# Pair adds of attention moved from VectorE to GpSimd, and the last stage split into separate loops

## The chip, the cores and the metric

One Trainium2 chip, all 8 NeuronCores. The batch has 8 elements; each core works one of them by itself, with its own copy of the weights. The metric is the device time of the slowest core, in microseconds.

## The reference

One layer on x of shape (8, 2048, 1024). Everything below is per batch element.

```python
xn = layernorm(x)                                   # no affine
s = LN(attn(xn) @ Wo + bo) * gamma + beta           # 16 heads of 64, causal
nodes = {-1: xn}
for c in range(6):                                  # six nodes, 8 heads of 128, not causal
    q = ew[c,0] * (nodes[in_q] @ We[eq] + be[eq])
    k = ew[c,1] * (nodes[in_k] @ We[ek] + be[ek])
    v = ew[c,2] * (nodes[in_v] @ We[ev] + be[ev])
    nodes[c] = act_w[c] * mha(q, k, v, Wq[c], Wk[c], Wv[c], Wo[c]) + q
g = silu(LN(nodes[5]) * ln_g + ln_b)
out = x + s * g
```

## The kernel before

The recording class `Prog` writes five instruction streams by hand, one for each engine; each runs strictly in the order in which `P.op` was called, and waits only for the semaphores that an operation names. SyncE's stream ("sync", SP in the profile) issues nearly all DMAs.

Activations lie in four large SBUF slots in bf16, weights in two buffers `wbuf`. `load_W` (L344) brings a 1024x1024 f32 matrix in eight pieces of 512 KB through two staging tiles `wstage`; a cast on GpSimd (L358) turns each piece into bf16. The casts take their places in GpSimd's stream where `load_W` is called.

First comes the layer norm of x, then the six nodes, then the 16-head attention "L0", its output projection to y, and the last stage. A node makes its projections, and then for each of 8 heads: q and k of the head into `qbuf` and `kbuf` (L869, evicted by L880), a bound for the softmax by sums of squares and their row maxima on VectorE (`emit_negM`, L491, L499, L508, L515), and two calls of `attention_qtile` (L548), each for 1024 queries against 16 key chunks of 128. At the last head (h == 7) the next two weights are requested between the head's q/k and its attention, so their sixteen casts stand there.

In `attention_qtile` a key chunk's scores are two matmuls of 512 columns (L564) into one of two PSUM tiles; ScalarE writes the exponentials into one of four tiles `attb` (L675). The six nodes use the pair mode: `pair_a` (L602) multiplies the first chunk's exponentials with v (L610), then adds the second chunk's onto the first's tile (L615). `pair_b` then sums the added tile over the keys with a column of ones (L625) and multiplies the second chunk's exponentials with v (L634). `pair_b` is held back until the scores of the next chunk have been issued. So per pair TensorE runs L610, L564, L625, L634, L564, and L625 waits for the add. The first chunk's tile is free for the next exponential when L625 has read it. There are 6 x 8 x 2 x 8 = 768 pairs. The L0 attention is causal and doesn't use the pair mode.

```python
            t_pr = P.op("vector", lambda v, a0=a0, a1=a1: v.tensor_tensor(
                attb[a0][:, 0:PW], attb[a0][:, 0:PW], attb[a1][:, 0:PW],
                ALU.add), waits=[r0, r1, t_av0], inc="tDVE")
```

The last stage (from L1020): `build_gam` broadcasts two parameter rows over the partitions, by a small DMA, a matmul with ones and a copy (L1026, L1030, L1034), once for gamma and beta and once for ln_g and ln_b. Then a loop over 16 token tiles of 128: `ln_tile` (L1041, work from L1042 to L1085) for y, `ln_tile` for node 5, the Silu on ScalarE (L1126), the load of x (L1130), the product and the sum (L1133, L1136) and the store (L1140). The transposed loads of the tile two steps ahead (L1106, L1111) are issued in each step; there are two `attb` tiles for each of the two layer norms. `ln_tile` calls Ln and Exp on ScalarE (L1068, L1071) for the reciprocal root.

Of the kernel before, what the change touches and what calls it, by code (L numbers as in the profile page):

```python
# [94 lines left out]
def build_nc(T=2048, debug=False):  # L95
    TC = T // 128
# [925 lines left out]

    def build_gam(i0, i1, ready, dst_fn, wgate=()):
        toks = []
        for j, i in enumerate((i0, i1)):
            tr = P.op(trq, lambda g, i=i: g.dma_start(  # L1026
                out=lrow[0:1, 0:1024], in_=W[vps[4 + i]].ap()[None, :]),
                waits=pser() + list(ready) + toks, inc="P", inc_n=16)
            for h2 in range(2):
# [8 lines left out]
                toks.append(te)
        return toks

    def ln_tile(dst_slot, eps, g0, g1, tc, ab, psb, q0, tk):  # L1041
        t1 = P.op("vector", lambda v, ab=ab, q0=q0: v.reduce_sum(  # L1042
            stat[:, q0:q0 + 1], attb[ab][:, 0:1024], axis=AX.X),
            waits=[tk], inc="tDVE")
        t4 = P.op("vector", lambda v, ab=ab, q0=q0, psb=psb:
                  v.scalar_tensor_tensor(
            ps[psb][:, 0:1024], attb[ab][:, 0:1024], 1.0,
            attb[ab][:, 0:1024], ALU.mult, ALU.mult,
            accum_out=stat[:, q0 + 1:q0 + 2]),
            waits=[tk, ps_last[psb]], inc="tDVE")  # L1050
        ps_last[psb] = t4
        tm = P.op("vector", lambda v, q0=q0: v.tensor_scalar(
            stat[:, q0:q0 + 1], stat[:, q0:q0 + 1], 1.0 / D, None,
            ALU.mult), waits=[t1], inc="tDVE")
        tq = P.op("vector", lambda v, q0=q0: v.tensor_tensor(
            stat[:, q0 + 2:q0 + 3], stat[:, q0:q0 + 1],
            stat[:, q0:q0 + 1], ALU.mult), waits=[tm], inc="tDVE")
        tv = P.op("vector", lambda v, q0=q0: v.tensor_scalar(
            stat[:, q0 + 1:q0 + 2], stat[:, q0 + 1:q0 + 2], 1.0 / D,
            None, ALU.mult), waits=[t4], inc="tDVE")  # L1060
        tv = P.op("vector", lambda v, q0=q0: v.tensor_tensor(
            stat[:, q0 + 1:q0 + 2], stat[:, q0 + 1:q0 + 2],
            stat[:, q0 + 2:q0 + 3], ALU.subtract),
            waits=[tv, tq], inc="tDVE")
        tv = P.op("vector", lambda v, q0=q0, eps=eps: v.tensor_scalar(
            stat[:, q0 + 1:q0 + 2], stat[:, q0 + 1:q0 + 2], 1.0, eps,
            ALU.mult, ALU.add), waits=[tv], inc="tDVE")
        t6 = P.op("scalar", lambda s, q0=q0: s.activation(  # L1068
            stat[:, q0 + 2:q0 + 3], stat[:, q0 + 1:q0 + 2], AF.Ln),
            waits=[tv], inc="tACT")  # L1070
        t7 = P.op("scalar", lambda s, q0=q0: s.activation(  # L1071
            stat[:, q0 + 1:q0 + 2], stat[:, q0 + 2:q0 + 3], AF.Exp,
            scale=-0.5), waits=[t6], inc="tACT")
        t7 = P.op("vector", lambda v, q0=q0: v.tensor_tensor(
            stat[:, q0 + 3:q0 + 4], stat[:, q0:q0 + 1],
            stat[:, q0 + 1:q0 + 2], ALU.mult), waits=[t7], inc="tDVE")
        t8 = P.op("vector", lambda v, ab=ab, q0=q0: v.tensor_scalar(
            attb[ab][:, 0:1024], attb[ab][:, 0:1024],
            stat[:, q0 + 1:q0 + 2], stat[:, q0 + 3:q0 + 4],
            ALU.mult, ALU.subtract), waits=[t7], inc="tDVE")  # L1080
        t9 = P.op("vector", lambda v, ab=ab, g0=g0: v.tensor_tensor(
            attb[ab][:, 0:1024], attb[ab][:, 0:1024], g0,
            ALU.mult), waits=[t8], inc="tDVE")
        t10 = P.op("vector", lambda v, ab=ab, g1=g1, ds=dst_slot, tc=tc:
                   v.tensor_tensor(  # L1085
            tchunk(ds, tc), attb[ab][:, 0:1024], g1,
            ALU.add), waits=[t9], inc="tDVE")
        attb_free[ab] = [t10]
        slot_written(dst_slot, tc % max(KC, TC), t10)
        return t10  # L1090
# [4 lines left out]
    gam_g = build_gam(2, 3, list(n5_spills) + gam_s, lambda j, h2: gamT2[
        :, j * 1024 + h2 * 512: j * 1024 + (h2 + 1) * 512],
        wgate=[wstage_free[0]])
    fio_free[2] = gam_g[-1]

    tkS, tkG = {}, {}  # L1100

    def issue_T(tc):
        if tc >= TC:
            return
        b = tc % 2
        tkS[tc] = P.op(trq, lambda g, tc=tc, b=b: g.dma_start(  # L1106
            out=attb[b][:, 0:1024], in_=y_sp.ap()[:, tc * 128:(tc + 1) * 128],
            transpose=True),
            waits=list(y_spills) + attb_free[b] + gam_s,
            inc=f"T{b}", inc_n=16)  # L1110
        tkG[tc] = P.op(trq, lambda g, tc=tc, b=b: g.dma_start(  # L1111
            out=attb[2 + b][:, 0:1024],
            in_=n5_sp.ap()[:, tc * 128:(tc + 1) * 128], transpose=True),
            waits=list(n5_spills) + attb_free[2 + b] + gam_g,
            inc=f"T{2 + b}", inc_n=16)
# [4 lines left out]
    for tc in range(TC):  # L1120
        b = tc % 2
        s_tok = ln_tile(Dv, 1e-5, gamT[:, 0:1024], gamT[:, 1024:2048],
                        tc, b, b, b * 4, tkS.pop(tc))
        g_tok = ln_tile(B, 1e-6, gamT2[:, 0:1024], gamT2[:, 1024:2048],
                        tc, 2 + b, 2 + b, 8 + b * 4, tkG.pop(tc))
        gs_tok = P.op("scalar", lambda s, tc=tc: s.activation(  # L1126
            tchunk(B, tc), tchunk(B, tc), AF.Silu), waits=[g_tok],
            inc="tACT")
        issue_T(tc + 2)
# [56 lines left out]
```

How the kernel before makes its waits and increments, by code:

```python
                def emit(eng):  # L70
                    for it in items:
                        if it[0] == "w":
                            eng.wait_ge(sems[it[1]], it[2])
                        else:
                            ins = it[1](eng)
                            if it[2] is not None:
                                ins.then_inc(sems[it[2]], it[3])
```

## Time and profile before

| | us |
|---|---|
| timed runs | 7867.5 and 8212.3, median 8039.9 |
| profiled execution | 7864.3 |
| its span, slowest core | 7862.8 |
| its cores | 7803.7 to 7862.8 |
| busy: TensorE matmul, ScalarE, VectorE, GpSimd | 5842.4, 2776.4, 2199.2, 364.4 |
| mean granted TensorE clock | 0.84 of 2.4 GHz |

The profile is of one execution, on the slowest core. PE is TensorE's matmuls, PEld its weight loads, DVE VectorE, ACT ScalarE, POOL GpSimd, SP the DMA-issuing SyncE. A number behind L is a line of the kernel. A chain row follows the work that ended last back through whatever released each step.

### The profile page before, as it was taken

What the parts mean: (1) busy time and instruction counts of PE and PEld (TensorE: products, weight loads), DVE (VectorE), ACT (ScalarE), POOL (GpSimd) and SP (SyncE); (2) the same over time, 40 slices, a digit from 0 to 9 for tenths busy, and PEclk for the clock granted to TensorE, in tenths of its full rate; (3) what the DMA queues carried; (4) which work ended last, traced back from release to release, by engine and by line L of the source; (5) the groups of instructions that cost most, each with busy time, mean ns of one, the idle gap of its engine ahead of it and who ended that gap; (6) DMA issues with size and microseconds to landing.
All of it is one profiled execution on the core that took longest, in us unless ns stands there. A gap on an engine that the chain in (4) does not pass through costs nothing.

```text
span 7862.8 us, 62389 instructions; the slowest of 8 cores (7803.7 to 7862.8 us)
## 1 busy us (share of the span) xinstructions
PE 5842.4 (74%) x21827; PEld 1917.2 (24%) x21827; DVE 2199.2 (28%) x3068; ACT 2776.4 (35%) x2642; POOL 364.4 (5%) x354
## 2 busy tenths in 40 slices
PE   0677797777987779877798777987777777877920
PEld 0222233222432223322233222332222311111200
DVE  3133321333113332133321333213332122222145
ACT  0155432544225442254421554315542133333312
POOL 0100011000010000100001000110001000000000
PEclk9988898888998989989899888998898865555655
DMA  2300032001420004200032000220004100000022
GB/s 74 103 1 0 6 102 64 0 1 33 113 70 0 1 27 113 75 0 1 19 91 85 0 1 9 93 92 1 0 1 107 38 0 0 0 0 0 11 66 74
DMA packets 204569, 289.39 MB, mean 37 GB/s; under 512 B 141576, under 2 KB 141800, under 8 KB 204268
## 3 DMA queue, kind: packets, MB, share of 16 engines
q1 hardware_dynamic: 204236, 285.39, 12.5%
q8 instruction: 187, 3.06, 0.2%
q14 instruction: 114, 0.93, 0.0%
q0 software_dynamic: 32, 0.00, 0.0%
HBM read 218.24 MB, written 33.55 MB: 32 GB/s over the span
## 4 chain that ended last, share of the span: by engine, by line
PE 67%; DVE 18%; issue 6%; ACT 4%; DMA 4%; SPq 1%; DVEq 1%; POOL 0%; ACTq 0%; POOLq 0%
PE ps L384 17%; PE ps L564 9%; PE ps L869 8%; DVE attb L615 6%; PE ps L625 6%; PE ps L634 5%; PE ps L447 5%; PE ps L610 5%; DVE stat L515 4%; PE ps L595 3%; PE ps L586 3%; PE ps L508 3%; DVE attb L499 2%; DMA fio<-x 2%; ACT attb L675 1%
## 5 line engine op out<-in xcount | busy, mean ns | idle before, releaser
L675 ACT ACTIVATE attb<-ps,negM,scal 128x1024 bf16<-128x1024 f32 x1536 | 1767.3, 1199 | 1927.9 <-DVE negM L531 1436.4
L384 PE MATMUL ps<-slot,wbuf 128*128 128x512 bf16 x6144 | 1368.3, 384 | 226.8 <-POOL wbuf L358 200.0
L564 PE MATMUL ps<-qbuf,kbuf 128*128 128x512 bf16 x3072 | 1026.8, 425 | 175.0 <-ACT attb L675 152.2
L615 DVE TENSOR_TENSOR attb<-attb 128x1024 bf16<-128x1024 bf16 x768 | 535.0, 697 | 1783.1 <-PE ps L610 1766.2
L384 PEld LDWEIGHTS ps<-slot,wbuf 128*128 128x128 bf16 x6144 | 604.7, 99 | 976.0 <-issue 267.5
L869 PE MATMUL ps<-slot,wbuf 128*128 128x512 bf16 x3072 | 691.8, 384 | 85.7 <-POOL wbuf L358 85.7
L625 PE MATMUL ps<-attb,ones_bf 128*1 128x512 bf16 x1536 | 475.4, 391 | 359.0 <-DVE attb L615 352.8
L508 PE MATMUL ps<-attb,ones_sq 128*128 128x512 bf16 (+1 forms) x512 | 237.1, 561 | 610.0 <-DVE attb L499 608.7
L358 POOL CAST wbuf<-wstage 128x1024 bf16<-128x1024 f32 x344 | 362.7, 1058 | 5762.7 <-DVE kbuf L880 3654.2
L675 ACT ACTIVATE attb<-ps,negM 128x1024 bf16<-128x1024 f32 (+7 forms) x384 | 328.2, 863 | 660.6 <-PE ps L564 658.3
L610 PE MATMUL ps<-attb,slot 128*128 128x512 bf16 x1536 | 494.6, 406 | 16.9 <-DVE slot L737 16.9
L634 PE MATMUL ps<-attb,slot 128*128 128x512 bf16 x1536 | 482.1, 397 | 0.0
L564 PEld LDWEIGHTS ps<-qbuf,kbuf 128*128 128x128 bf16 x3072 | 278.7, 104 | 789.6 <-issue 630.4
L447 PE MATMUL ps<-wbuf,slot 128*128 128x512 bf16 x1792 | 394.6, 382 | 44.4 <-POOL wbuf L358 43.4
L515 DVE TENSOR_REDUCE stat<-ps 128x1 f32<-128x1024 f32 x256 | 313.5, 1225 | 391.3 <-PE ps L508 391.3
L869 PEld LDWEIGHTS ps<-slot,wbuf 128*128 128x128 bf16 x3072 | 299.6, 99 | 467.2 <-issue 123.3
L407 ACT ACTIVATE slot<-ps,beT 128x1024 bf16<-128x1024 f32 x120 | 133.7, 1114 | 701.9 <-PE ps L384 701.9
L564 PE MATMUL ps<-slot 64*128 64x512 bf16 x768 | 359.8, 577 | 16.8 <-ACT attb L675 16.6
L415 DVE TENSOR_SCALAR slot<-ps,beT 128x1024 bf16<-128x1024 f32 x120 | 154.0, 1284 | 722.9 <-PE ps L384 722.9
L880 DVE CAST qbuf<-ps 128x1024 bf16<-128x1024 f32 x96 | 117.5, 1224 | 679.1 <-PE ps L869 679.1
L595 PE MATMUL ps<-attb,slot 128*64 128x512 bf16 (+3 forms) x656 | 291.4, 525 | 0.0
L586 PE MATMUL ps<-attb,ones_bf 128*1 128x512 bf16 (+3 forms) x656 | 280.7, 510 | 2.8 <-DVE attb L686 2.8
(105 smaller groups left out, 2571.2 us busy)
## 6 DMA issues: line engine op xcount, KB each, us to landing
wstage<-fWe SPq DMA_DIRECT2D x120, 512.0 KB, 4.3
wstage<-fWv SPq DMA_DIRECT2D x48, 512.0 KB, 4.2
wstage<-fWq SPq DMA_DIRECT2D x48, 512.0 KB, 4.3
wstage<-fWk SPq DMA_DIRECT2D x48, 512.0 KB, 4.3
wstage<-fWo SPq DMA_DIRECT2D x48, 512.0 KB, 4.2
slot<-n_sp SPq DMA_DIRECT2D x40, 512.0 KB, 9.2
fio<-x SPq DMA_DIRECT2D x32, 512.0 KB, 4.1
n_sp<-slot SPq DMA_DIRECT2D x32, 512.0 KB, 2.6
```

What stands on the lines that cost most here:

```text
L384: t.matmul(ps[pb][:, sg * SEG:(sg + 1) * SEG], wtile(ws, kc, do * 128, 128), fchunk(ss, kc, th * TW + sg * SEG, SEG), start=(kc == 0), sto ...
L447: pb=pb, ws=wslot, ss=src_slot: t.matmul(ps[pb][:, half * 512:(half + 1) * 512], fchunk(ss, kc, tc * 128, 128), wtile(ws, kc, half * 512, ...
L515: t_mx = P.op("vector", lambda v, dst=dst: v.reduce_max(stat[:, dst:dst + 1], ps[3][:, 0:NH], axis=AX.X), waits=[t_nm], inc="tDVE")
L564: t_s = P.op("tensor", lambda t, kc=kc, sg=sg, pb=pb: t.matmul(ps[pb][:, sg * PSEG:(sg + 1) * PSEG], kf_tile_fn(kc), q_rhs_fn(sg * PSEG, P ...
L586: l_first=l_first, l_last=l_last: t.matmul(ps[3][0:1, o:o + w], ones_bf[:, 0:1], attb[ab][:, o:o + w], start=l_first, stop=l_last),
L595: av_stop=av_stop: t.matmul(ps[2][obase:obase + dh, o:o + w], v_tile_fn(kc), attb[ab][:, o:o + w], start=av_first, stop=av_stop, tile_posi ...
L610: first=(j0 == 0): t.matmul(ps[2][obase:obase + dh, o:o + w], v_tile_fn(kc0), attb[a0][:, o:o + w], start=first, stop=False, tile_position ...
L615: t_pr = P.op("vector", lambda v, a0=a0, a1=a1: v.tensor_tensor(attb[a0][:, 0:PW], attb[a0][:, 0:PW], attb[a1][:, 0:PW], ALU.add), waits=[ ...
L625: t.matmul(ps[3][0:1, o:o + w], ones_bf[:, 0:1], attb[a0][:, o:o + w], start=first, stop=last),
L634: last=(j1 == n_kc - 1): t.matmul(ps[2][obase:obase + dh, o:o + w], v_tile_fn(kc1), attb[a1][:, o:o + w], start=False, stop=last, tile_pos ...
L675: off=off: s.activation(attb[ab][:, off:PW], ps[pb][:, off:PW], AF.Exp, bias=negM[:, nc_:nc_ + 1], scale=scale_col),
L869: src_sl=src_sl: t.matmul(ps[pb][:, sg * SEG:(sg + 1) * SEG], wtile(wsl, kc, h * 128, 128), fchunk(src_sl, kc, th * TW2 + sg * SEG, SEG), ...
```

## The change

There are two edits. The first puts the pair add (L615) on GpSimd, with the same operands and the same waits. The second rewrites the last stage: all sixteen y tiles are normalised, then the second pair of parameter rows is broadcast, then all sixteen node-5 tiles are normalised, then all sixteen Silus, and then come product, sum, load and store for each tile. Both loops use `attb` 0 and 1 and the PSUM tiles 0 and 1, and both pairs of rows use `gamT`; a tile's transposed load is issued at the head of its own step and waits for the tile two steps before.

```diff
-            t_pr = P.op("vector", lambda v, a0=a0, a1=a1: v.tensor_tensor(
+            t_pr = P.op("gpsimd", lambda v, a0=a0, a1=a1: v.tensor_tensor(
                 attb[a0][:, 0:PW], attb[a0][:, 0:PW], attb[a1][:, 0:PW],
-                ALU.add), waits=[r0, r1, t_av0], inc="tDVE")
+                ALU.add), waits=[r0, r1, t_av0], inc="tPOOL")
...
-    def ln_tile(dst_slot, eps, g0, g1, tc, ab, psb, q0, tk):
...
+    def ln_apply_loop(dst_slot, src_sp, src_ready, eps, gam_toks):
+        toks = []
+        for tc in range(TC):
+            b = tc % 2
+            tk = P.op(trq, lambda g, tc=tc, b=b, a=src_sp: g.dma_start(
+                out=attb[b][:, 0:1024], in_=a.ap()[:, tc * 128:(tc + 1) * 128],
+                transpose=True),
+                waits=list(src_ready) + attb_free[b], inc=f"T{b}", inc_n=16)
...
-    gam_s = build_gam(0, 1, y_spills, lambda j, h2: gamT[
-        :, j * 1024 + h2 * 512: j * 1024 + (h2 + 1) * 512])
-    gam_g = build_gam(2, 3, list(n5_spills) + gam_s, lambda j, h2: gamT2[
...
+    gam_s = build_gam(0, 1, y_spills)
+    s_toks = ln_apply_loop(Dv, y_sp, y_spills, 1e-5, gam_s)
+    gam_g = build_gam(2, 3, s_toks)
+    g_toks = ln_apply_loop(B, n5_sp, n5_spills, 1e-6, gam_g)
+    gs_toks = []
+    for tc in range(TC):
+        gs_toks.append(P.op("scalar", lambda s, tc=tc: s.activation(
+            tchunk(B, tc), tchunk(B, tc), AF.Silu), waits=[g_toks[tc]],
+            inc="tACT"))
```

The normalisation's own operations are the same. Where instructions stand is shown in three places.

GpSimd's stream, from the first weight cast through the second node, where before 328 casts stand in one row (L358 casts weights; L615 is the pair add; x is how many in a row):

```order
+L358 CAST wbuf<-wstage 128x1024 x32
+L615 TENSOR_TENSOR attb<-attb 128x1024 x112
+L358 CAST wbuf<-wstage 128x1024 x16
+L615 TENSOR_TENSOR attb<-attb 128x1024 x16
+L358 CAST wbuf<-wstage 128x1024 x32
+L615 TENSOR_TENSOR attb<-attb 128x1024 x112
+L358 CAST wbuf<-wstage 128x1024 x16
+L615 TENSOR_TENSOR attb<-attb 128x1024 x16
```

A node's first seven heads have their 112 adds between the casts of its own weights and the sixteen casts of the next ones; the eighth head's sixteen adds stand behind those sixteen casts.

VectorE's stream before, around one head's two attention calls (L732 and L737 finish a call's output, L880 evicts the next head's q and k):

```order
L531 TENSOR_SCALAR negM<-stat,scal 128x1
L615 TENSOR_TENSOR attb<-attb 128x1024 x8
L732 CAST wb_sb<-ps 128x1024
L737 TENSOR_TENSOR slot<-ps,wb_sb 128x1024
L615 TENSOR_TENSOR attb<-attb 128x1024 x8
L880 CAST qbuf<-ps 128x1024 x2
```

And the same place after the change:

```order
L531 TENSOR_SCALAR negM<-stat,scal 128x1
L732 CAST wb_sb<-ps 128x1024
L737 TENSOR_TENSOR slot<-ps,wb_sb 128x1024
L880 CAST qbuf<-ps 128x1024 x2
```

The adds are gone from VectorE and nothing else moved there.

SyncE's DMA stream in the last stage before, from its last broadcast (y_sp and n_sp are the spilled y and node 5):

```order
L1026 DMA fio<-fln_b 1x1024
L1106 DMA_TRANSPOSE attb<-y_sp 128x1024
L1111 DMA_TRANSPOSE attb<-n_sp 128x1024
L1106 DMA_TRANSPOSE attb<-y_sp 128x1024
L1111 DMA_TRANSPOSE attb<-n_sp 128x1024
L1106 DMA_TRANSPOSE attb<-y_sp 128x1024
L1111 DMA_TRANSPOSE attb<-n_sp 128x1024
L1130 DMA fio<-x 128x1024
L1140 DMA out<-fio 128x1024
```

And after:

```order
L1024 DMA fio<-agamma 1x1024
L1024 DMA fio<-abeta 1x1024
L1043 DMA_TRANSPOSE attb<-y_sp 128x1024 x16
L1024 DMA fio<-fln_g 1x1024
L1024 DMA fio<-fln_b 1x1024
L1043 DMA_TRANSPOSE attb<-n_sp 128x1024 x16
L1112 DMA fio<-x 128x1024
L1122 DMA out<-fio 128x1024
L1112 DMA fio<-x 128x1024
L1122 DMA out<-fio 128x1024
```

The transposed loads now stand in two blocks, with the second pair of parameter rows between them, and the load of x for the next tile stands behind the store of the one before.

## Rows read from the trace of the kernel before

**Rows 1.** The page's chain that ended last: by engine, then by line.
```profile
PE 67%; DVE 18%; issue 6%; ACT 4%; DMA 4%; SPq 1%; DVEq 1%; POOL 0%; ACTq 0%; POOLq 0%
PE ps L384 17%; PE ps L564 9%; PE ps L869 8%; DVE attb L615 6%; PE ps L625 6%; PE ps L634 5%; PE ps L447 5%; PE ps L610 5%; DVE stat L515 4%; PE ps L595 3%; PE ps L586 3%; PE ps L508 3%; DVE attb L499 2%; DMA fio<-x 2%; ACT attb L675 1%
```

**Rows 2.** Costliest groups of the page: the add, the ones-row matmul, the cast.
```profile
L615 DVE TENSOR_TENSOR attb<-attb 128x1024 bf16<-128x1024 bf16 x768 | 535.0, 697 | 1783.1 <-PE ps L610 1766.2
...
L625 PE MATMUL ps<-attb,ones_bf 128*1 128x512 bf16 x1536 | 475.4, 391 | 359.0 <-DVE attb L615 352.8
...
L358 POOL CAST wbuf<-wstage 128x1024 bf16<-128x1024 f32 x344 | 362.7, 1058 | 5762.7 <-DVE kbuf L880 3654.2
```

**Rows 3.** Timeline of one steady pair: start, us, engine, line, out<-in, [idle before <-releaser].
```profile
573.00 0.69 DVE L615 TENSOR_TENSOR attb<-attb 128x1024 bf16<-128x1024 bf16 x1 [2.25 <-PE ps L610]
...
573.83 0.59 PE L625 MATMUL ps<-attb,ones_bf 128*1 128x512 bf16 x2 [0.31 <-DVE attb L615]
...
574.80 0.59 PE L564 MATMUL ps<-qbuf,kbuf 128*128 128x512 bf16 x2
...
575.23 0.59 PE L610 MATMUL ps<-attb,slot 128*128 128x512 bf16 x2
...
575.87 0.59 PE L564 MATMUL ps<-qbuf,kbuf 128*128 128x512 bf16 x2
575.93 0.69 DVE L615 TENSOR_TENSOR attb<-attb 128x1024 bf16<-128x1024 bf16 x1 [2.25 <-PE ps L610]
```

**Rows 4.** Timeline where TensorE waits for a GpSimd cast, 232 to 237 us.
```profile
232.36 1.04 POOL L358 CAST wbuf<-wstage 128x1024 bf16<-128x1024 f32 x1 [1.70 <-DMA wstage<-fWe]
...
233.76 3.57 PE L384 MATMUL ps<-slot,wbuf 128*128 128x512 bf16 x8 [200.04 <-POOL wbuf L358]
```

**Rows 5.** Timelines of GpSimd, 970 to 1018 us, and VectorE, 993 to 995 us.
```profile
974.81 2.35 POOL L358 CAST wbuf<-wstage 128x1024 bf16<-128x1024 f32 x2 [606.82 <-DVE kbuf L880]
...
1015.96 1.04 POOL L358 CAST wbuf<-wstage 128x1024 bf16<-128x1024 f32 x1 [1.42 <-DMA wstage<-fWe]
...
993.73 1.22 DVE L615 TENSOR_TENSOR attb<-attb 128x1024 bf16<-128x1024 bf16 x1 [4.36 <-PE ps L610]
```

**Rows 6.** Windows (length, busy (x) of PE, PEld, DVE, ACT, POOL, PEclk): maxima, steady, L0.
```profile
460.00:480.00 20.00, 8.73 (x28) 2.44 (x26) 10.39 (x14) 1.72 (x2) 0.00 (x0) 0.66 0.00 0
572.00:584.00 12.00, 10.59 (x43) 3.08 (x41) 2.77 (x4) 9.45 (x9) 0.00 (x0) 1.00 0.00 1
6300.00:6400.00 100.00, 80.42 (x205) 14.47 (x205) 26.93 (x54) 35.97 (x42) 0.00 (x0) 0.62 0.00 0
```

**Rows 7.** Timeline at the start of a head's attention: its first two adds.
```profile
566.38 0.69 DVE L615 TENSOR_TENSOR attb<-attb 128x1024 bf16<-128x1024 bf16 x1 [4.02 <-PE ps L610]
...
570.06 0.69 DVE L615 TENSOR_TENSOR attb<-attb 128x1024 bf16<-128x1024 bf16 x1 [2.98 <-PE ps L610]
```

**Rows 8.** Timeline of the tail: a broadcast, layer norms' starts, load, add, store.
```profile
7513.42 0.22 SPq L1026 DMA_DIRECT2D fio<-fln_g  x1
...
7528.61 1.21 DVE L1042 TENSOR_REDUCE stat<-attb 128x1 f32<-128x1024 bf16 x1
...
7534.98 1.21 DVE L1042 TENSOR_REDUCE stat<-attb 128x1 f32<-128x1024 bf16 x1
...
7710.56 0.56 SPq L1130 DMA_DIRECT2D fio<-x  x1
...
7714.85 1.23 DVE L1136 TENSOR_TENSOR fio<-fio 128x1024 f32<-128x1024 f32 x1 [1.73 <-DMA fio<-x]
...
7716.14 0.34 SPq L1140 DMA_DIRECT2D out<-fio  x1
```

**Rows 9.** Groups by line of the tail, 7480 to 7863 us: output add and Silu.
```profile
L1136 DVE TENSOR_TENSOR fio<-fio 128x1024 f32<-128x1024 f32 x16 | 19.6, 1226 | 28.3 <-DMA fio<-x 28.1
...
L1126 ACT ACTIVATE slot<-slot 128x1024 bf16<-128x1024 bf16 x16 | 16.9, 1056 | 0.2
```

**Rows 10.** DMA issues of the tail: x count, KB each, us to landing.
```profile
out<-fio SPq DMA_DIRECT2D x16, 512.0 KB, 2.6
```

More of the change, by code:

```diff
@@ L1019, in build_nc, with build_gam @@
     wbuf_free[wo_b].append(t_y)
-    gamT2 = wstage[0].ap().bitcast(BF16)
-    def build_gam(i0, i1, ready, dst_fn, wgate=()):
+    def build_gam(i0, i1, ready):
         toks = []
@@ L1029, in build_gam @@
             for h2 in range(2):
-                tm = P.op("tensor", lambda t, h2=h2: t.matmul(
+                tm = P.op("tensor", lambda t, j=j, h2=h2: t.matmul(
                     ps[3][:, h2 * 512:(h2 + 1) * 512], ones_f32r[0:1, :],
@@ L1034, in build_gam @@
                 te = P.op("vector", lambda v, j=j, h2=h2: v.tensor_copy(
-                    dst_fn(j, h2), ps[3][:, h2 * 512:(h2 + 1) * 512]),
-                    waits=[tm] + list(wgate), inc="tDVE")
+                    gamT[:, j * 1024 + h2 * 512: j * 1024 + (h2 + 1) * 512],
+                    ps[3][:, h2 * 512:(h2 + 1) * 512]), waits=[tm], inc="tDVE")
                 ps_last[3] = te
@@ L1039, in build_gam @@
         return toks
-    def ln_tile(dst_slot, eps, g0, g1, tc, ab, psb, q0, tk):
[L1042 to L1090, printed above, removed]
@@ L1092, in build_nc @@
-    fio_free[2] = ps_last[2]
-    gam_s = build_gam(0, 1, y_spills, lambda j, h2: gamT[
-        :, j * 1024 + h2 * 512: j * 1024 + (h2 + 1) * 512])
-    gam_g = build_gam(2, 3, list(n5_spills) + gam_s, lambda j, h2: gamT2[
[L1096 to L1115, printed above, removed]
@@ L1117, in build_nc @@
-    issue_T(0)
-    issue_T(1)
+    def ln_apply_loop(dst_slot, src_sp, src_ready, eps, gam_toks):
[6 more added lines that the diff above has]
+                waits=list(src_ready) + attb_free[b], inc=f"T{b}", inc_n=16)
+            q0 = 8 + b * 4
+            t1 = P.op("vector", lambda v, b=b, q0=q0: v.reduce_sum(
+                stat[:, q0:q0 + 1], attb[b][:, 0:1024], axis=AX.X),
+                waits=[tk] + list(gam_toks), inc="tDVE")
+            t4 = P.op("vector", lambda v, b=b, q0=q0: v.scalar_tensor_tensor(
+                ps[b][:, 0:1024], attb[b][:, 0:1024], 1.0,
+                attb[b][:, 0:1024], ALU.mult, ALU.mult,
+                accum_out=stat[:, q0 + 1:q0 + 2]),
+                waits=[tk, ps_last[b]], inc="tDVE")
+            ps_last[b] = t4
+            tm = P.op("vector", lambda v, q0=q0: v.tensor_scalar(
+                stat[:, q0:q0 + 1], stat[:, q0:q0 + 1], 1.0 / D, None,
+                ALU.mult), waits=[t1], inc="tDVE")
+            tq = P.op("vector", lambda v, q0=q0: v.tensor_tensor(
+                stat[:, q0 + 2:q0 + 3], stat[:, q0:q0 + 1],
+                stat[:, q0:q0 + 1], ALU.mult), waits=[tm], inc="tDVE")
+            tv = P.op("vector", lambda v, q0=q0: v.tensor_scalar(
+                stat[:, q0 + 1:q0 + 2], stat[:, q0 + 1:q0 + 2], 1.0 / D,
+                None, ALU.mult), waits=[t4], inc="tDVE")
+            tv = P.op("vector", lambda v, q0=q0: v.tensor_tensor(
+                stat[:, q0 + 1:q0 + 2], stat[:, q0 + 1:q0 + 2],
+                stat[:, q0 + 2:q0 + 3], ALU.subtract),
+                waits=[tv, tq], inc="tDVE")
+            tv = P.op("vector", lambda v, q0=q0, eps=eps: v.tensor_scalar(
+                stat[:, q0 + 1:q0 + 2], stat[:, q0 + 1:q0 + 2], 1.0, eps,
+                ALU.mult, ALU.add), waits=[tv], inc="tDVE")
+            t6 = P.op("scalar", lambda s, q0=q0: s.activation(
+                stat[:, q0 + 2:q0 + 3], stat[:, q0 + 1:q0 + 2], AF.Ln),
+                waits=[tv], inc="tACT")
+            t7 = P.op("scalar", lambda s, q0=q0: s.activation(
+                stat[:, q0 + 1:q0 + 2], stat[:, q0 + 2:q0 + 3], AF.Exp,
+                scale=-0.5), waits=[t6], inc="tACT")
+            t7 = P.op("vector", lambda v, q0=q0: v.tensor_tensor(
+                stat[:, q0 + 3:q0 + 4], stat[:, q0:q0 + 1],
+                stat[:, q0 + 1:q0 + 2], ALU.mult), waits=[t7], inc="tDVE")
+            t8 = P.op("vector", lambda v, b=b, q0=q0: v.tensor_scalar(
+                attb[b][:, 0:1024], attb[b][:, 0:1024],
+                stat[:, q0 + 1:q0 + 2], stat[:, q0 + 3:q0 + 4],
+                ALU.mult, ALU.subtract), waits=[t7], inc="tDVE")
+            t9 = P.op("vector", lambda v, b=b: v.tensor_tensor(
+                attb[b][:, 0:1024], attb[b][:, 0:1024], gamT[:, 0:1024],
+                ALU.mult), waits=[t8], inc="tDVE")
+            t10 = P.op("vector", lambda v, b=b, ds=dst_slot, tc=tc:
+                       v.tensor_tensor(
+                tchunk(ds, tc), attb[b][:, 0:1024], gamT[:, 1024:2048],
+                ALU.add), waits=[t9], inc="tDVE")
+            attb_free[b] = [t10]
+            slot_written(dst_slot, tc % max(KC, TC), t10)
+            toks.append(t10)
+        return toks
@@ L1121, in build_nc @@
         b = tc % 2
[L1122 to L1129, printed above, removed]
         tx = P.op(pln, lambda g, tc=tc, b=b: g.dma_start(
@@ L1134, in build_nc @@
             fio[2][:, :], tchunk(Dv, tc), tchunk(B, tc), ALU.mult),
-            waits=[s_tok, gs_tok, fio_free[2]], inc="tDVE")
+            waits=[s_toks[tc], gs_toks[tc], fio_free[2]], inc="tDVE")
         t2 = P.op("vector", lambda v, b=b: v.tensor_tensor(
```

## The prediction, made before the changed kernel ran

> **What bounds the kernel now.** I read the chain that ended last first: TensorE carries 67% of the span and VectorE 18%, and a single VectorE line, the pair add L615, is 6% of the span, far more than its weight as work [rows 1]. The costliest groups say why: 768 adds of 697 ns, and ahead of the ones-row matmul L625 TensorE stood idle for 352.8 us, nearly all of it for that add [rows 2]. GpSimd is almost empty, 344 weight casts in the whole span [rows 2].
>
> One steady pair in order of time settles it [rows 3]. The add starts at 573.00, takes 0.69, L625 starts at 573.83, 0.14 after its end; then come L625, L634, scores L564 and L610, two matmuls each, and the next add starts at 575.93, after L610's last. The period is 2.93 us: 0.69 for the add, 0.14 of hand-over, 2.10 of matmuls and hand-back. The scores group issued at 575.87 runs beside the add, which is why TensorE sees only part of it as idle; but the loop goes through the whole add. So the attention of the six nodes is a serial loop TensorE, add, TensorE, and every nanosecond more in the add is a nanosecond more in the span, 768 times over. ScalarE is not the bound there: it waits for the same L625 to get its buffer back.
>
> **The add itself.** 768 adds leave VectorE and stand in GpSimd's queue. The trace has no two-input GpSimd operation, so its time is bounded. Below, the one-input cast of the same 128x1024, 1.04 us [rows 4]: it moves 4 bytes in and 2 out per element, the add 2+2 in and 2 out, so if bytes decide, the add costs the same. In between, two operands fetched one after the other cost two passes, 2.08. Above, a third pass for the write, 3.12. I take two passes, 2.08: the cast is the only GpSimd row of this size, and an add asks it for one more operand per element. 
> The hand-over is dearer too. A cast that TensorE waited for ended at 233.40 and its matmul started at 233.76, 0.36 later [rows 4], against 0.14 behind VectorE: plus 0.22. Per pair that is 2.08 - 0.69 + 0.22 = 1.61 us, and 768 x 1.61 = 1236 us. With 1.04 it would be 0.57 and 438, with 3.12 2.65 and 2035. Nothing covers it: what ran beside the add, one scores group of 0.43, already does. VectorE has less to do, but nobody waits for it there except through this add.
>
> **The queue it is put into.** At a node's last head (h=7) sixteen casts of the next weights are queued ahead of that head's sixteen adds. They start when the head's k is evicted, 974.81, and are paced by their DMAs; the last ends at 1015.96 + 1.04 = 1017.00. The first add of that head ran on VectorE at 993.73 [rows 5]. In GpSimd's order it can't start before 1017.0: 23 us, and behind the waiting L625 stands all of TensorE's attention. Six nodes: 6 x 23 = 138 us. The other casts stand behind adds that are long finished, and cost nothing. In return, adds slowed by a cast beside them (1.22 instead of 0.69, the same row) go; a few microseconds, not counted.
>
> **The clock.** Two matmuls of a group take 0.43 us in the steady pair, at a granted clock of 1.00 (2.4 GHz) [rows 3, 6]; at 1.2 GHz a matmul takes 0.43, as the eight in 3.57 us show that follow a long idle stretch [rows 4]. A pair at the lower level costs four groups (the fifth runs beside the add) x 0.43 = 1.72 us more. The trace has one pair, at the start of a head, that ran partly so: 566.38 to 570.06, 3.68 instead of 2.93 [rows 7]. Does the longer gap lower the clock? In steady attention 43 matmuls in 12 us (3.6 a us) hold 1.00; the stage of the row maxima, 28 in 20 us (1.4 a us), has 0.66 [rows 6]. The new pair has ten matmuls in 2.93 + 1.61 = 4.54 us, 2.2 a us. A straight line between the two gives 0.78, so 44% of the time at the lower level, in which pairs last 6.26 us: (0.44/6.26) / (0.44/6.26 + 0.56/4.54) = 36% of the pairs. I take a third: 256 x 1.72 = 440 us. Ends: none, 0, and all, 768 x 1.72 = 1321. Last, the L0 stage has 2.05 matmuls a us and 0.62 [rows 6], but half of its scores' rows are idle, so it isn't the same load. The Trainium skill, "TensorE: Matmul & The Clock Gate", section on the HAM clock gate, says that the lower clock is the default and activity lifts it; the rows agree in direction (1.00 where TensorE is fed densely, 0.66 in the stage of the maxima). By it the sum would lie between those two ends.
>
> **The tail.** Before, each token tile does the s layer norm, the g one, the Silu and the output together. After, sixteen s tiles, then two broadcast rows, then sixteen g tiles, then sixteen Silus, then sixteen outputs. One layer norm takes 7534.98 - 7528.61 = 6.37 us of VectorE's order where no table load comes between [rows 8]. Both pairs of broadcasts still stand alone: before, the second pair ran 7513.42 to 7528.61, 15.2 us [rows 8]; it is moved, not saved. The transposed loads now have two buffers, but a tile of 6.37 us covers a load. ScalarE no longer alternates between Silu and Ln/Exp, so the table loads go; a Silu of 1056 ns is shorter than an output tile [rows 9]. The outputs lose their cover: on SP's queue the load of x for tile n+1 stands behind the store of tile n. From the add L1136 at 7714.85 the store issues 1.29 later at 7716.14, its issue is 0.34, and the load took 4.29 from issue to its add (7710.56 to 7714.85) [rows 8]: 5.92 a tile. Sum from 7513.42: 16 x 6.37 + 15.2 + 16 x 6.37 + about 1 for the first Silu + two operations of 1.23 + 15 x 5.92 + 2.6 for the last store [rows 9, 10] = 314. Before it was 7862.8 - 7513.4 = 349. The tail gains 35 us; if load and store together stretch a tile to 8 us, nothing.
>
> **Sum.** Against the profiled execution's own 7864.3 (span 7862.8, so 1.5 outside): + 1236 + 138 + 440 - 35 = 9643. The two timed runs are 7867.5 and 8212.3, median 8040; I forecast against the execution that I read, and a run like the longer one would end some 4% higher.
>
> **The rivals.**
> *The clock holds.* The matmuls of a pair still come in one burst, and 2.2 a us may be enough. For it: 1.00 is kept over the whole steady stretch [rows 6]. Against it: the idle part of a pair grows from some 0.8 to 2.4 us. Time: 9643 - 440 = 9203.
> *The clock is lost for good.* L0's 0.62 at nearly the same count speaks for it, the half rows there against. Time: 9643 - 440 + 1321 = 10524.
> *One pass.* The add takes 1.04 because bytes decide. The period is 3.50, 2.9 matmuls a us, clock kept: 7864 + 438 + 138 - 35 = 8405.
> *Not slower.* GpSimd packs two 16-bit elements a step as VectorE does (697 ns against 1226 [rows 2, 9]), so the add takes half of the cast, 0.52. Then 0.05 x 768 = 38, and 7864 + 38 + 138 - 35 = 8005, plus 1.8%. It decides below 0.55 us an add; nothing on GpSimd in the trace is that fast at this size, and the queue term alone eats most of the room.
> **How the numbers follow.** Forecast with part of the clock lost 0.55; clock holds 0.17; clock lost 0.13; one pass 0.10; not slower 0.02; the rest, 0.03, is an add of three passes (above 10400). The likeliest is 9643, rounded 9640. The range takes in the clock cases mostly: 9080 to 10350, below "the clock holds" and short of "lost for good"; some 2 in 10 stay outside. Within 2% of before is about what a measurement of this kernel can tell from no change: faster 0.01, same 0.02, slower 0.97.
>
> **What would show it.** The page should list L615 on GpSimd x768 with a mean of 2.1 to 2.3 us; L625's idle time should rise from 353 to some 1500 us; in each node's last head the first add should stand behind the sixteenth cast, some 43 us after the first; the steady pair should last 4.5 us at clock 1.00 and 6.3 at 0.50; PEclk in the attention slices should drop from 9 to 7 or 8; the tail should be 315 us from the first broadcasts' end. I am wrong if GpSimd's mean lies near 1.0, if the pairs don't lengthen by what the add does, or if the tail's change is larger than that of attention.

## The result and the profile after

| | before | after |
|---|---|---|
| median | 7866.0 us (10 runs) | 9682.0 us (11 runs) |
| ratio, 95% interval | | 1.227 [1.223, 1.231] |
| span of the profiled execution, slowest core | 7862.8 | 9661.3 |

The change makes the kernel 23% slower; the forecast was 9640. The spans differ by 1798.5 us. In some executions, of whatever kernel, four of the cores or all eight run at a lower clock and longer; the medians include these, the ratios leave them out, and where the profile below is of such an execution, cores 0 to 3 are read.

The page of the changed kernel, its clock by slices, the chain that ended last and three of the costliest groups:

```profile
PEclk9877788777797777987778977779777787555565
...
PE 60%; POOL 18%; DVE 9%; issue 5%; DMA 5%; ACT 2%; SPq 1%; DVEq 0%; POOLq 0%; ACTq 0%
POOL attb L615 17%; PE ps L384 14%; PE ps L564 9%; PE ps L869 7%; PE ps L634 6%; PE ps L625 6%; PE ps L610 6%; PE ps L447 4%; DVE stat L515 3%; PE ps L595 3%; PE ps L586 3%; PE ps L508 2%; DVE attb L499 2%; DMA fio<-x 1%; DMA wstage<-fWe 1%
...
L615 POOL TENSOR_TENSOR attb<-attb 128x1024 bf16<-128x1024 bf16 x768 | 1623.7, 2114 | 3915.4 <-PE ps L610 3902.2
L625 PE MATMUL ps<-attb,ones_bf 128*1 128x512 bf16 x1536 | 565.7, 457 | 1583.0 <-POOL attb L615 1583.0
...
L358 POOL CAST wbuf<-wstage 128x1024 bf16<-128x1024 f32 x344 | 360.1, 1051 | 2058.1 <-DMA wstage<-fWe 981.3
```

The pair add was 6% of the chain on VectorE [rows 1]; it is now 17% on GpSimd. It takes 2114 ns instead of 697 [rows 2], and TensorE's idle time ahead of L625 went from 353 to 1583 us, nearly the 1500 that the forecast named. The casts haven't changed. The clock digits of the attention slices are mostly 7.

A steady pair of the changed kernel in order of time, first at the upper clock, then across a change of clock:

```profile
642.47 2.12 POOL L615 TENSOR_TENSOR attb<-attb 128x1024 bf16<-128x1024 bf16 x1 [2.40 <-PE ps L610]
...
644.73 0.59 PE L625 MATMUL ps<-attb,ones_bf 128*1 128x512 bf16 x2 [1.77 <-POOL attb L615]
...
646.12 0.59 PE L610 MATMUL ps<-attb,slot 128*128 128x512 bf16 x2
...
646.76 0.59 PE L564 MATMUL ps<-qbuf,kbuf 128*128 128x512 bf16 x2
646.87 2.12 POOL L615 TENSOR_TENSOR attb<-attb 128x1024 bf16<-128x1024 bf16 x1 [2.28 <-PE ps L610]
...
649.12 0.79 PE L625 MATMUL ps<-attb,ones_bf 128*1 128x512 bf16 x2 [1.77 <-POOL attb L615]
...
650.67 1.06 PE L564 MATMUL ps<-qbuf,kbuf 128*128 128x512 bf16 x2
...
651.52 1.06 PE L610 MATMUL ps<-attb,slot 128*128 128x512 bf16 x2
...
652.73 2.11 POOL L615 TENSOR_TENSOR attb<-attb 128x1024 bf16<-128x1024 bf16 x1 [3.75 <-PE ps L610]
```

From add to add 646.87 - 642.47 = 4.40 us, where it was 2.93 [rows 3]. The add's end (642.47 + 2.12) is followed by L625 0.14 later, as behind VectorE. The next pair takes 5.86: L634 to L610 now last 1.03 to 1.06 a group in place of 0.59, which is TensorE at 1.2 GHz. The window from the first to the last add, a row with its length, the busy time (and count) of each engine and, third from the right, the granted clock; first of the changed kernel:

```profile
400.00:7800.00 7400.00, 5108.13 (x17535) 1689.61 (x17533) 1051.31 (x1119) 2250.37 (x1968) 1922.88 (x1055) 0.78 0.09 27
```

and of the kernel before:

```profile
400.00:5970.00 5570.00, 4429.57 (x17539) 1552.78 (x17540) 1584.48 (x1887) 2220.84 (x1970) 304.62 (x288) 0.90 0.12 37
```

0.78 where it was 0.90. Taken over all 672 intervals between adds of the same attention call, a pair lasts 5.09 us on the mean, and 46% of that time lies at the lower clock (44 to 46% on the eight cores), where the forecast had 44%. The 84 intervals wholly at the upper one last 4.40; the median of the 71 wholly at the lower one is 6.09, where the forecast had 6.26.

GpSimd at the last head of node 5:

```profile
7652.18 2.11 POOL L615 TENSOR_TENSOR attb<-attb 128x1024 bf16<-128x1024 bf16 x1 [2.71 <-PE ps L610]
7674.35 2.34 POOL L358 CAST wbuf<-wstage 128x1024 bf16<-128x1024 f32 x2 [20.06 <-DVE kbuf L880]
...
7712.30 1.04 POOL L358 CAST wbuf<-wstage 128x1024 bf16<-128x1024 f32 x1 [1.66 <-DMA wstage<-aWq]
7715.19 1.04 POOL L358 CAST wbuf<-wstage 128x1024 bf16<-128x1024 f32 x1 [1.85 <-DMA wstage<-aWq]
7716.19 2.12 POOL L615 TENSOR_TENSOR attb<-attb 128x1024 bf16<-128x1024 bf16 x1
```

The sixteen casts stand ahead of the first add, which starts as the last of them ends. From the start of one head's last add to that of the next head's first, 39.3 us go by on the mean at an ordinary head, and 63 to 64 at each of the six last heads: 24 us more. Before it was 37.1 against 35.7, so 23 of them come from the queue.

The last stage, with layer norms, and then the outputs:

```profile
9337.45 0.24 SPq L1024 DMA_DIRECT2D fio<-abeta  x1
...
9345.03 1.22 DVE L1048 TENSOR_REDUCE stat<-attb 128x1 f32<-128x1024 bf16 x1
...
9351.34 1.21 DVE L1048 TENSOR_REDUCE stat<-attb 128x1 f32<-128x1024 bf16 x1
...
9453.86 0.22 SPq L1024 DMA_DIRECT2D fio<-fln_b  x1
...
9461.56 1.22 DVE L1048 TENSOR_REDUCE stat<-attb 128x1 f32<-128x1024 bf16 x1
...
9561.23 1.28 ACT L1105 ACT_TABLE_LOAD   x1
...
9573.26 0.34 SPq L1122 DMA_DIRECT2D out<-fio  x1
...
9576.21 1.23 DVE L1115 TENSOR_TENSOR fio<-slot 128x1024 f32<-128x1024 bf16 x1 [3.03 <-DMA out<-fio]
9578.15 1.23 DVE L1118 TENSOR_TENSOR fio<-fio 128x1024 f32<-128x1024 f32 x1 [0.71 <-DMA fio<-x]
9579.45 0.34 SPq L1122 DMA_DIRECT2D out<-fio  x1
```

A layer norm is 6.31 us of VectorE (9351.34 - 9345.03), one table load is left for all Silus, and the output tile shown takes 6.2 us (9579.45 - 9573.26); the mean of all fifteen steps from store to store is 6.14. From the issue of the second parameter row's DMA (before 7505.78) the stage lasts 9661.3 - 9337.45 = 323.9 us; before it was 7862.8 - 7505.8 = 357.0. It gained 33 us.

### The profile page after: what moved, and what is told of

It reads as the page before. It is cut to its first block, busy times and chain, and to the rows that moved or that the text cites. A ratio compares the mean times of both kernels' runs of the same rounds, so it can differ in the third digit from the quotient of the medians.

```text
span 9661.3 us, 62523 instructions; the slowest of 8 cores (9597.8 to 9661.3 us)
## 1 busy us (share of the span) xinstructions
PE 6526.1 (68%) x21827; PEld 2054.4 (21%) x21827; DVE 1665.5 (17%) x2300; ACT 2767.5 (29%) x2612; POOL 1985.3 (21%) x1122
## 4 chain that ended last, share of the span: by engine, by line
PE 60%; POOL 18%; DVE 9%; issue 5%; DMA 5%; ACT 2%; SPq 1%; DVEq 0%; POOLq 0%; ACTq 0%
POOL attb L615 17%; PE ps L384 14%; PE ps L564 9%; PE ps L869 7%; PE ps L634 6%; PE ps L625 6%; PE ps L610 6%; PE ps L447 4%; DVE stat L515 3%; PE ps L595 3%; PE ps L586 3%; PE ps L508 2%; DVE attb L499 2%; DMA fio<-x 1%; DMA wstage<-fWe 1%
## 5 line engine op out<-in xcount | busy, mean ns | idle before, releaser
L675 ACT ACTIVATE attb<-ps,negM,scal 128x1024 bf16<-128x1024 f32 x1536 | 1798.5, 1201 | 3312.0 <-PE ps L625 1610.9
L615 POOL TENSOR_TENSOR attb<-attb 128x1024 bf16<-128x1024 bf16 x768 | 1623.7, 2114 | 3915.4 <-PE ps L610 3902.2
L625 PE MATMUL ps<-attb,ones_bf 128*1 128x512 bf16 x1536 | 565.7, 457 | 1583.0 <-POOL attb L615 1583.0
L384 PE MATMUL ps<-slot,wbuf 128*128 128x512 bf16 x6144 | 1366.9, 383 | 221.4 <-POOL wbuf L358 199.0
L564 PE MATMUL ps<-qbuf,kbuf 128*128 128x512 bf16 x3072 | 1301.7, 524 | 138.9 <-ACT attb L675 123.8
L869 PE MATMUL ps<-slot,wbuf 128*128 128x512 bf16 x3072 | 748.3, 406 | 83.9 <-POOL wbuf L358 83.9
L358 POOL CAST wbuf<-wstage 128x1024 bf16<-128x1024 f32 x344 | 360.1, 1051 | 2058.1 <-DMA wstage<-fWe 981.3
L610 PE MATMUL ps<-attb,slot 128*128 128x512 bf16 x1536 | 671.6, 532 | 35.6 <-DVE slot L737 35.6
L732 DVE CAST wb_sb<-ps 128x1024 bf16<-128x1024 f32 (+1 forms) x128 | 156.3, 1221 | 2808.4 <-PE ps L723 2808.4
L634 PE MATMUL ps<-attb,slot 128*128 128x512 bf16 x1536 | 635.4, 506 | 0.0
L564 PEld LDWEIGHTS ps<-qbuf,kbuf 128*128 128x128 bf16 x3072 | 354.2, 124 | 890.9 <-issue 806.2
L880 DVE CAST qbuf<-ps 128x1024 bf16<-128x1024 f32 x96 | 117.6, 1225 | 2422.2 <-PE ps L869 2422.2
L625 PEld LDWEIGHTS ps<-attb,ones_bf 128*1 128x1 bf16 x1536 | 87.2, 80 | 2103.8 <-issue 2103.8
L564 PE MATMUL ps<-slot 64*128 64x512 bf16 x768 | 360.2, 577 | 16.8 <-ACT attb L675 16.6
L710 ACT ACTIVATE fio<-ps 1x1024 f32<-1x1024 f32 x128 | 129.7, 1013 | 833.7 <-PE ps L625 721.3
```

What stands on the lines that cost most here:

```text
L358: tcast = P.op("gpsimd", lambda g, q=q, sb_=sb_, b=b: g.tensor_copy(wbuf[b][:, q * 1024:(q + 1) * 1024], wstage[sb_][:, :]), waits=[tld] + ...
L384: t.matmul(ps[pb][:, sg * SEG:(sg + 1) * SEG], wtile(ws, kc, do * 128, 128), fchunk(ss, kc, th * TW + sg * SEG, SEG), start=(kc == 0), sto ...
L564: t_s = P.op("tensor", lambda t, kc=kc, sg=sg, pb=pb: t.matmul(ps[pb][:, sg * PSEG:(sg + 1) * PSEG], kf_tile_fn(kc), q_rhs_fn(sg * PSEG, P ...
L610: first=(j0 == 0): t.matmul(ps[2][obase:obase + dh, o:o + w], v_tile_fn(kc0), attb[a0][:, o:o + w], start=first, stop=False, tile_position ...
L615: t_pr = P.op("gpsimd", lambda v, a0=a0, a1=a1: v.tensor_tensor(attb[a0][:, 0:PW], attb[a0][:, 0:PW], attb[a1][:, 0:PW], ALU.add), waits=[ ...
L625: t.matmul(ps[3][0:1, o:o + w], ones_bf[:, 0:1], attb[a0][:, o:o + w], start=first, stop=last),
```

## The experiments

Ratios are to the kernel before, run beside. Their times below are made with its 7866 us, as are those of after (9651 by its ratio).

**e1, the adds alone; e2, the last stage alone.** e1 is before with only this operation moved, and its semaphore with it:

```diff
-            t_pr = P.op("vector", lambda v, a0=a0, a1=a1: v.tensor_tensor(
+            t_pr = P.op("gpsimd", lambda v, a0=a0, a1=a1: v.tensor_tensor(
                 attb[a0][:, 0:PW], attb[a0][:, 0:PW], attb[a1][:, 0:PW],
-                ALU.add), waits=[r0, r1, t_av0], inc="tDVE")
+                ALU.add), waits=[r0, r1, t_av0], inc="tPOOL")
```

> Only the adds go to GpSimd; the last stage is that of before. If the two edits are independent and the new last stage is worth 33 us (349 before, 316 after, from the end of the first broadcasts to the end), this takes the changed kernel's 9682 plus 33: 9715 us, 1.235 of before. If the last stage gives nothing, 9682; if it costs, below that.

Measured: 1.230 [1.227, 1.234], 9677 us. That is 27 us above the changed kernel, with the interval's half width at 28 (and the changed kernel's own at 32), so in keeping with 33 and too coarse to say more.

e2 is after with that edit undone.

> Only the last stage is new; the adds stay on VectorE. By the same theory 7866 - 33 = 7833 us, ratio 0.996, with 31 table loads of ScalarE gone and 5.9 us for each output tile. Rival: the outputs have lost their cover and eat what the table loads give: 7866 or more.

Measured: 0.9945 [0.993, 0.996], 7823 us: 43 us gained, 29 to 57 by the interval. The last stage is a small gain, and the rival falls. The two edits are nearly independent: the whole loss is the add's.

**e3, the last head's adds on VectorE.** After, with

```diff
-            t_pr = P.op("gpsimd", lambda v, a0=a0, a1=a1: v.tensor_tensor(
+            t_pr = P.op("vector" if "h7" in P.tag else "gpsimd",
+                        lambda v, a0=a0, a1=a1: v.tensor_tensor(
...
-                ALU.add), waits=[r0, r1, t_av0], inc="tPOOL")
+                ALU.add), waits=[r0, r1, t_av0],
+                inc="tDVE" if "h7" in P.tag else "tPOOL")
```

> The changed kernel, but the sixteen adds of each node's last head (96 of 768) stay on VectorE. Queue theory: these adds no longer stand behind sixteen casts, so 6 x 23 = 137 us go, beside 96 x about 2.2 us for the shorter pairs: 9682 - 137 - 211 = 9334 us. Rival, that the place in the queue costs nothing because the head waits for its row maxima anyway: only the 211 go, 9471 us.

Measured: 1.184 [1.179, 1.189], 9310 us, 341 less than after. The queue theory said 348, the rival 211; the interval is 40 us to each side, some 50 with that of after, so the rival lies well outside. An eighth of the adds carried a fifth of the loss, since they also waited for casts.

**e4, TensorE's gap filled.** After, with the scores beside the add computed four times over:

```diff
-            for sg in range(NSEG_P):
+            reps = 4 if (pair_mode and j >= 4 and j % 2 == 0) else 1
+            for rr_ in range(reps):
+                for sg in range(NSEG_P):
...
```

> The changed kernel, but the scores group that stands beside each steady add is computed four times into the same PSUM tile (six more matmuls, 1.3 us at 2.4 GHz, inside the 2.25 us that TensorE waits). The output is unchanged. Clock theory: the gap in TensorE's work lowers the granted clock to 1.2 GHz about half of the time, which costs some 570 us in all; filled, the clock stays at 1.00 in steady attention and a pair lasts 4.40: 9682 - 500 = about 9180 us (9120 to 9280). Rival, that pairs last 5.09 instead of 4.40 for another reason (GpSimd against TensorE or ScalarE on SBUF): no gain, 9682 or more, and the clock's rise changes nothing.

Measured: 1.171 [1.165, 1.176], 9210 us: 440 us gained by adding 3456 matmuls, with an interval of 43 us to each side, some 55 with that of after. The same place of the timeline in e4:

```profile
640.95 1.89 PE L566 MATMUL ps<-qbuf,kbuf 128*128 128x512 bf16 x8
641.05 2.12 POOL L617 TENSOR_TENSOR attb<-attb 128x1024 bf16<-128x1024 bf16 x1 [2.29 <-PE ps L612]
...
643.31 0.59 PE L627 MATMUL ps<-attb,ones_bf 128*1 128x512 bf16 x2 [0.47 <-POOL attb L617]
...
643.83 0.60 PE L636 MATMUL ps<-attb,slot 128*128 128x512 bf16 x2
...
644.70 0.59 PE L612 MATMUL ps<-attb,slot 128*128 128x512 bf16 x2
645.45 2.12 POOL L617 TENSOR_TENSOR attb<-attb 128x1024 bf16<-128x1024 bf16 x1 [2.29 <-PE ps L612]
```

and its attention as a whole, as above:

```profile
400.00:7400.00 7000.00, 5431.21 (x21217) 1946.26 (x21216) 1058.21 (x1127) 2226.22 (x1976) 1922.96 (x1054) 0.87 0.10 30
```

The eight matmuls at 640.95 end before the add does, and the pair from 641.05 to 645.45 lasts the same 4.40 us. The mean of all 672 intervals fell from 5.09 to 4.50, and the share of their time at the lower clock from 46% to 12% (11 to 12% on the eight cores). GpSimd's add kept its duration, so it was TensorE's idling that cost the clock, and the rival falls.

**e6 and e9, the add split in halves.** e6 gives VectorE columns 0 to 511 and GpSimd 512 to 1023, both at once, with L625 waiting for both:

```diff
-            t_pr = P.op("gpsimd", lambda v, a0=a0, a1=a1: v.tensor_tensor(
-                attb[a0][:, 0:PW], attb[a0][:, 0:PW], attb[a1][:, 0:PW],
-                ALU.add), waits=[r0, r1, t_av0], inc="tPOOL")
+            t_p2 = P.op("gpsimd", lambda v, a0=a0, a1=a1: v.tensor_tensor(
+                attb[a0][:, 512:PW], attb[a0][:, 512:PW], attb[a1][:, 512:PW],
+                ALU.add), waits=[r0, r1, t_av0], inc="tPOOL")
+            t_pr = P.op("vector", lambda v, a0=a0, a1=a1: v.tensor_tensor(
+                attb[a0][:, 0:512], attb[a0][:, 0:512], attb[a1][:, 0:512],
+                ALU.add), waits=[r0, r1, t_av0], inc="tDVE")
...
-                        waits=[t_pr, t_on1] +
+                        waits=[t_pr, t_p2, t_on1] +
```

> The changed kernel with each add split: columns 0 to 511 on VectorE, 512 to 1023 on GpSimd at the same time. If GpSimd's time goes by the element, its half takes 1.06 to 1.1 us, a pair 2.94 - 0.69 + 1.1 = 3.35, the clock holds: 7866 - 33 + 137 + 768 x 0.42 = about 8290 us. If the two engines take turns at SBUF (0.39 + 1.06 one after the other) a pair is 3.7: about 8560. If GpSimd's 2.11 us is mostly a fixed start, the half is near 2 and the time near 9550.

Measured: 1.088 [1.086, 1.091], 8558 us, where taking turns said 8560. Two adds of e6, one steady pair apart:

```profile
641.29 0.42 DVE L618 TENSOR_TENSOR attb<-attb 128x512 bf16<-128x512 bf16 x1 [3.25 <-PE ps L610]
641.34 1.39 POOL L615 TENSOR_TENSOR attb<-attb 128x512 bf16<-128x512 bf16 x1 [2.29 <-PE ps L610]
...
642.87 0.59 PE L628 MATMUL ps<-attb,ones_bf 128*1 128x512 bf16 x2 [1.05 <-POOL attb L615]
...
644.97 0.42 DVE L618 TENSOR_TENSOR attb<-attb 128x512 bf16<-128x512 bf16 x1 [3.25 <-PE ps L610]
645.01 1.39 POOL L615 TENSOR_TENSOR attb<-attb 128x512 bf16<-128x512 bf16 x1 [2.29 <-PE ps L610]
```

A pair is 3.68 us. VectorE's half takes 0.42, GpSimd's 1.39, more than half of 2.11. The two start 0.04 to 0.05 apart, so they don't take strict turns; e9 makes them. Against e6 it puts VectorE's half first, as `t_p1`, and lets GpSimd's wait for it:

```diff
-                ALU.add), waits=[r0, r1, t_av0], inc="tPOOL")
+                ALU.add), waits=[t_p1], inc="tPOOL")
```

> The split add again, but GpSimd's half waits until VectorE's half is done, so neither disturbs the other. In the split side by side GpSimd's half took 1386 ns. If it was held by VectorE's reads, it takes 1.04 to 1.08 us alone (half of 2114), and its end comes no earlier than before by more than the hand-over: a pair of 2.10 + 0.41 + 0.1 + 1.06 + 0.14 = 3.8 us against 3.68, and a total of 8573 + 768 x 0.12 = about 8665 us. If instead a half costs 1.39 because a good part of GpSimd's time is fixed, it stays at 1.39 and the pair is 4.14: about 8930 us.

No interval came out for it. Measured on cores 0 to 3 of its profiled execution: 8802 to 8826 us, where e6's eight cores took 8496 to 8582. The adds of core 1, by their line:

```profile
L618 POOL TENSOR_TENSOR attb<-attb x768: 1147/1149/1152, 401.1 to 6967.1; 128x512 bf16<-128x512 bf16 x192
```

1149 ns alone, against a median of 1392 side by side: VectorE's add held it up by 0.24 of its own 0.42 us. The pair comes to 3.96. Neither of my two totals (8665, 8930) was met; the expected half, 1.06, left out a fixed part. So e6's 8560 was met by luck: its 3.7 was counted from strict turns and a half of 1.06, while the runs show an overlap that costs 0.24 and a half of 1.15, and strict turns cost 3.96. With 2114 ns for 1024 columns and 1149 for 512, GpSimd needs 965 ns for 512 columns, 1.88 a column, and 184 for each instruction. So splitting can't help here: even side by side the loop is slower than VectorE alone.

**e5, no pair add; e7, a better output loop; e8, both.** All three have the adds off GpSimd and the new last stage. e5:

```diff
-        pair_mode = (diag_off is None and n_kc % 2 == 0 and n_kc >= 4)
+        pair_mode = False
```

> No pair adds at all: each key chunk's exponentials go through the ones-row matmul by themselves, with the new last stage. Theory that the add is a serial link of the loop: without it a pair is twelve matmuls of 0.215 = 2.58 us on TensorE, beside 2.3 us on ScalarE, instead of 2.94: 7866 - 33 - 768 x 0.3 = about 7600 us (7550 to 7700). Rival: ScalarE's exponentials wait for the later release of their tiles and bind, or TensorE's clock falls under the load: 7830 or more.

No interval came out for it. The profiled execution took 7789.8 us, its cores 7712 to 7788; e2's were 7767 to 7828, so the gain is some 40 to 60 us and not 230. Two key chunks of its steady loop:

```profile
600.83 0.59 PE L564 MATMUL ps<-qbuf,kbuf 128*128 128x512 bf16 x2
...
601.36 0.59 PE L586 MATMUL ps<-attb,ones_bf 128*1 128x512 bf16 x2
...
601.88 0.60 PE L595 MATMUL ps<-attb,slot 128*128 128x512 bf16 x2
...
602.33 0.59 PE L564 MATMUL ps<-qbuf,kbuf 128*128 128x512 bf16 x2
...
602.85 0.59 PE L586 MATMUL ps<-attb,ones_bf 128*1 128x512 bf16 x2
...
603.82 0.59 PE L564 MATMUL ps<-qbuf,kbuf 128*128 128x512 bf16 x2
```

A chunk lasts 1.49 us, so two last 2.99 (603.82 - 600.83), no less than the pair's 2.93. No wait of TensorE stands in these rows: L586 starts 0.53 after L564 (601.36 - 600.83) and L595 0.52 after L586, where I had counted 0.43 for every group; only from L595 to the next L564 is it 0.45. Since the steady loop is no shorter, the gain must lie between the calls, where the last adds had no scores beside them, and the traces of e2 and e5 bear that out. From a call's first exponential to its last e5 takes 22.52 us and e2 22.38; from there to the next call's first it takes 5.88 instead of 6.50 inside a head, and 33.8 instead of 34.3 at the next head. In all, from the first exponential of the six nodes to the last, e5 is 37 us shorter (5533 against 5570).

e7 has a second output tile and the load of x two tiles ahead:

```diff
+    obuf = [fio[2], wstage[0]]
+    obuf_free = [fio_free[2], wstage_free[0]]
...
+        if tc + 2 < TC:
+            txs[tc + 2] = load_x(tc + 2)
```

> Adds on VectorE, the new last stage, and in it a second output tile (a staging tile that is free by then) and the load of x two tiles ahead. If the outputs' 5.9 us a tile are the serial chain store, load, add, they fall to what the DMA engines need for 1 MB, some 4 us: 7833 - 16 x 1.9 = about 7803 us, 0.992 of before. Rival: load and store already saturate the DMA engines at 5.9 us: 7833.

Measured: 0.993 [0.990, 0.996], 7808 us, span 7781.8 against e2's 7828.2. The intervals of e2 and e7 overlap, so the ratio alone doesn't settle it; the stores in its timeline do:

```profile
7742.09 0.34 SPq L1129 DMA_DIRECT2D out<-fio  x1
...
7744.86 0.34 SPq L1129 DMA_DIRECT2D out<-wstage  x1
...
7748.62 0.34 SPq L1129 DMA_DIRECT2D out<-fio  x1
...
7751.72 0.34 SPq L1129 DMA_DIRECT2D out<-wstage  x1
...
7755.86 0.34 SPq L1129 DMA_DIRECT2D out<-fio  x1
```

An output tile takes 3.4 us (four in 7755.86 - 7742.09 = 13.8) in place of 6.2. The outputs were a serial chain, not bound by the DMA engines.

> No pair adds and the last stage of e7 together. If both theories hold the gains add up: about 7600 - 30 = 7570 us, the fastest of all. If one of them is wrong it equals the other kernel's time.

Measured: 0.983 [0.981, 0.985], 7731 us. It is the fastest of all and is 1.7% below the kernel before and not the 3.8% expected. Against e7 the dropped add is worth 1.0%, give or take 0.4.

## Why the prediction was right

The time came out 42 us above the forecast (11 by the ratio's 9651), but two terms missed by more, in opposite directions: the add with its hand-over was 115 us too large, the clock 130 too small. The mechanism of each part but the hand-over was right; that the total came so near is luck. By parts of the 1798.5 us:

| term | forecast | measured |
|---|---|---|
| add and hand-over, 768 pairs at the upper clock | 1236 | 768 x (4.40 - 2.94) = 1121 |
| queue behind the casts | 138 | 23 to 24 each, about 140 |
| lower clock | 440 | the rest, 570; e4 took back 440 of it |
| last stage | -35 | -33 |

- The serial loop: right. The pair grew by what the add grew; nothing hid it.
- The hand-over, 0.36 behind GpSimd: wrong. The step that failed read one wait that ended a 200 us idle stretch as the cost of every hand-over. Measured it is 0.14, as behind VectorE; GpSimd starts 0.04 to 0.05 later behind TensorE. The trace of before already had eight more waits of TensorE for a cast, after 14 to 22 us of idling, and in them the hand-over was 0.25 to 0.29, as in this one (1322.73 - 1321.40 - 1.04 = 0.29):

```profile
1321.40 1.04 POOL L358 CAST wbuf<-wstage 128x1024 bf16<-128x1024 f32 x1 [1.74 <-DMA wstage<-fWk]
...
1322.73 1.86 PE L869 MATMUL ps<-slot,wbuf 128*128 128x512 bf16 x4 [14.18 <-POOL wbuf L358]
```

Whether the long idling or the cast makes them dearer stays open; the add's waits follow 1.8 us of idling. Together they put 768 x 0.18, about 140 us, too much into the sum; the add's 0.034 more took 26 back.
- The queue: right, and e3 shows it by taking it away.
- The clock: the mechanism right, the size too small. The time at the lower level was 46% in place of 44%, and a pair there cost 1.69 us more (6.09 - 4.40) in place of 1.72, but I then took a third of the pairs, and counted pairs alone. The straight line that gave the 44% is no rule: for e9's pairs, ten matmuls in 3.96 us, it gives a clock of 0.83, and core 1 had 0.94. The mean pair lost 0.69 us, not 0.57, which is 464 us in the 672 intervals. The rest lies between the calls, where the projections of the next head begin at the lower clock: at an ordinary head that gap grew from 35.7 to 39.3 us, of which the longer add explains 1.5. "The clock holds" (9203) is near where e4 went (9210), when TensorE was kept busy; "lost for good" did not happen.
- The last stage: right to 2 us. I had the load of x as the serial link of the outputs, 5.92 a tile, and measured are 6.14; L1118 does wait for the load last. What I didn't have is a second chain only 0.6 to 0.7 us shorter: L1115 waits for the store to free the only output tile. e7 loosened both.

## What to carry to other kernels

When an operation stands in a loop between two waits of TensorE, price it by its whole duration times its count, whatever the busy shares say, and remember that moving it to an idle engine moves it behind that engine's other instructions too. A longer wait inside such a loop can cost twice, once as time and once through TensorE's clock; the clock term here was some 570 of 1799 us, and filling the gap gave back 440. A single hand-over read after a long idle stretch is not the price of a hand-over in a loop.
